# Sorting the edges of a graph kernel with a bitonic network in SBUF instead of two radix passes

**Profile.** One profiled execution on the slowest core, in us unless ns is written; L12 is line 12 of the kernel. 1 busy time (PEld: TensorE's weight loads), 2 busy tenths in 40 slices (PEclk: granted clock), 3 DMA queues, 4 the chain that ended last, 5 costly groups with the idle time before them and its releaser, 6 DMA issues. The chain is left out here.

```text
span 11007.4 us, 100283 instructions
## 1 busy us (share of the span) xinstructions
PE 4483.3 (41%) x19189; PEld 2989.0 (27%) x19189; DVE 5304.6 (48%) x13843; ACT 3141.7 (29%) x7532; POOL 8131.3 (74%) x8194
## 2 busy tenths in 40 slices
PE   5544322122210110555745475556555564547220
PEld 2211121122110110333523353334333343335220
DVE  4444311111118116555955496557755694547219
ACT  5200011111115106112721163115511361117105
POOL 4766577777778776776977788777877697764778
PEclk7655555555555555777967797778877787779555
DMA  1111222222229228223722273226522462239229
GB/s 50 47 49 47 59 65 62 65 59 61 61 64 265 76 66 282 59 59 101 204 63 59 54 215 99 60 59 167 142 60 59 123 186 60 59 82 316 79 65 274
DMA packets 490676, 1123.54 MB, mean 102 GB/s; under 512 B 158705, under 2 KB 235208, under 8 KB 490528
## 3 DMA queue, kind: packets, MB, share of 16 engines
q1 hardware_dynamic: 296096, 773.19, 24.6%
q0 software_dynamic: 194432, 348.81, 12.1%
HBM read 716.35 MB, written 405.08 MB: 102 GB/s over the span
## 5 line engine op out<-in xcount | busy, mean ns | idle before, releaser
L429 POOL DMA_INDIRECT by_low<-row,place_i x392 | 376.3, 960 | 267.4 <-DVE place_i L372 143.0
L429 POOL DMA_INDIRECT by_key<-row,place_i x392 | 375.8, 959 | 189.9 <-issue 127.3
L415 PE MATMUL counts<-equal,notbefore 128*128 128x256 bf16 x784 | 277.9, 377 | 529.8 <-DVE place L366 526.0
L954 POOL DMA_INDIRECT h4rows<-h,h4source_rows x392 | 388.1, 990 | 130.3 <-issue 111.1
L954 POOL DMA_INDIRECT h1rows<-h,h1source_rows x392 | 388.1, 990 | 130.2 <-issue 112.3
L954 POOL DMA_INDIRECT h3rows<-h,h3source_rows x392 | 387.9, 990 | 130.1 <-issue 113.1
L954 POOL DMA_INDIRECT h2rows<-h,h2source_rows x392 | 387.7, 989 | 129.1 <-issue 111.5
L954 POOL DMA_INDIRECT h0rows<-h,h0source_rows x392 | 387.2, 988 | 128.0 <-issue 108.2
L366 DVE CUSTOM_DVE_ANT_0 unused<-equal,counts 128x256 f32<-128x256 bf16 x784 | 298.2, 417 | 116.1 <-PE counts L406 113.1
L756 PE MATMUL fturned<-ident,frows 128*128 128x128 f32 x196 | 54.5, 434 | 694.7 <-DMA frows<-h,fsource_rows 694.7
L986 PE MATMUL h0t_src<-ident,h0rows 128*128 128x128 f32 x196 | 54.6, 434 | 630.2 <-DMA h0rows<-h,h0source_rows 630.2
(11 more groups left out here) (499 smaller groups left out, 20555.6 us busy)
## 6 DMA issues: line engine op xcount, KB each, us to landing
agg_s<-zero SPq DMA_DIRECT2D x50, 500.0 KB
agg_d<-zero SPq DMA_DIRECT2D x50, 500.0 KB
enode<-in_x SPq DMA_DIRECT2D x50, 448.0 KB
eagg_in<-agg_s SPq DMA_DIRECT2D x50, 448.0 KB
h<-eresult SPq DMA_DIRECT2D x50, 448.0 KB
gnode<-h SPq DMA_DIRECT2D x50, 448.0 KB
gagg_in<-agg_d SPq DMA_DIRECT2D x50, 448.0 KB
h<-gresult SPq DMA_DIRECT2D x50, 448.0 KB
```

Source lines behind the costliest of these rows:

```text
L415: nc.tensor.matmul(counts[:, 2 * k + which, 0:DIG], g.notbefore[:, :], equal[:, k, u, :], start=False, stop=False, skip_group_check=True). ...
L429: nc.gpsimd.indirect_dma_start(out=tables[k][:, :], out_offset=bass.IndirectOffsetOnAxis(ap=place_i[:, par, k, u:u + 1], axis=0), in_=row[ ...
L954: nc.gpsimd.indirect_dma_start(out=rows[:, par, k, u, :], out_offset=None, in_=table, in_offset=bass.IndirectOffsetOnAxis(ap=source_rows[: ...
```

**Old kernel.**

| | value |
|---|---|
| time, median of 3 runs | 11011.02 us (11007.88 to 11012.63) |
| span of the profiled execution | 11007.4 us |
| PE (TensorE) busy | 4483.3 us, 41% |
| DVE (VectorE) busy | 5304.6 us, 48% |
| ACT (ScalarE) busy | 3141.7 us, 29% |
| POOL (GpSimd) busy | 8131.3 us, 74% |
| moved by DMA | 1123.54 MB, mean 102 GB/s |

**Reference program.**

```python
def _hconv(x, W, b, src, dst):          # N_NODES = 50000, N_HEDGES = 10000
    x = x @ W
    ones = jnp.ones(src.shape, x.dtype)
    deg_n = jax.ops.segment_sum(ones, src, num_segments=N_NODES)
    deg_e = jax.ops.segment_sum(ones, dst, num_segments=N_HEDGES)
    Dinv = jnp.where(deg_n > 0, 1.0 / deg_n, 0.0)
    Binv = jnp.where(deg_e > 0, 1.0 / deg_e, 0.0)
    he = Binv[:, None] * jax.ops.segment_sum(x[src], dst, num_segments=N_HEDGES)
    out = Dinv[:, None] * jax.ops.segment_sum(he[dst], src, num_segments=N_NODES)
    return out + b
...
x = _layernorm(x + _L0_gnn_ref(x, edge_index, ...), axis=-1)   # two _hconv
x = _layernorm(x + _L1_gnn_ref(x, src, dst), axis=-1)          # x + segment_sum(x[src], dst)
x = _layernorm(x + _L2_gnn_ref(x, edge_index, ...), axis=-1)   # five attention layers over the edges
x = _layernorm(x + _L3_gnn_ref(x, src, dst, edge_weight, ...), axis=-1)
```

**Change tried.**

`count_digits`, both `rank_pass` calls and `second_digit` go. `sort_edges` packs each key and the edge's other end into one 32-bit word that is ordered as a float, for both orders at once (128 partitions x 2 x 256 words), and sorts with a bitonic network of 120 compare steps on VectorE. A compare step is one greater-than over 128 elements per partition, a min and a max over 256 each, and two predicated copies over 128 each, which carry the edge weight of the first order; ScalarE copies the weights to the other buffer ahead of them. Directions are kept by flipping signs between stages. For distances over more than one row, TensorE transposes words and weights into PSUM and back, 14 times. `describe` takes the sorted keys from SBUF, in rows of 256, and its columns no longer go through DRAM. The 50 fills of 500 KB for each of the two tables of sums now lie in `sum_segments` "a" (for the table that "b" writes) and "b" (for the other), one behind the load of flags of each chunk. The diff, cut:

```diff
+def sort_edges(nc, g, dst, src, weight, key, pay, wt):
...
+        word = sb("word", [P, 2, 2, F])
+        w = sb("w", [P, 2, F])
+        swap = sb("swap", [P, F // 2], I32)
...
+        turned = ctx.enter_context(nc.psum_tensor("sort_turned", [P, 4, F], F32))
+        zero = sb("zero", [NP, FILL * D // NP])
...
+        stages_b = {k: range(k - 9, -1, -1) for k in range(9, 16)}
...
+            def link(ins):
+                at[0] += 1
+                ins.then_inc(step, 1)
+                dve.wait_ge(step, at[0])
+
+            def compare(j):
+                old, new = cur[0], 1 - cur[0]
+                x = word[:, old, :, :].rearrange("p a f -> p (a f)").rearrange("p (b two r) -> p b two r", two=2,
+                                                                              r=1 << j)
+                y = word[:, new, :, :].rearrange("p a f -> p (a f)").rearrange("p (b two r) -> p b two r", two=2,
+                                                                              r=1 << j)
+                half = F // (2 << j)
+                u = w[:, old, :].rearrange("p (b two r) -> p b two r", two=2, r=1 << j)
+                v = w[:, new, :].rearrange("p (b two r) -> p b two r", two=2, r=1 << j)
+                m = swap[:, :].rearrange("p (b r) -> p b r", r=1 << j)
+                link(nc.vector.tensor_tensor(m, x[:, 0:half, 0, :], x[:, 0:half, 1, :], ALU.is_gt))
+                nc.vector.tensor_tensor(y[:, :, 0, :], x[:, :, 0, :], x[:, :, 1, :], ALU.min)
+                nc.vector.tensor_tensor(y[:, :, 1, :], x[:, :, 0, :], x[:, :, 1, :], ALU.max)
+                copies[0] += 1
+                dve.wait_ge(weights_copied, copies[0])
+                nc.vector.copy_predicated(v[:, :, 0, :], m, u[:, :, 1, :])
+                link(nc.vector.copy_predicated(v[:, :, 1, :], m, u[:, :, 0, :]))
+                cur[0] = new
+
+            def flip(pattern):
+                old, new = cur[0], 1 - cur[0]
+                return nc.vector.tensor_tensor(word[:, new, :, :], word[:, old, :, :],
+                                               pattern.to_broadcast([P, 2, F]), ALU.mult)
...
+            link(nc.vector.scalar_tensor_tensor(out=code[:, :, :], in0=dist[:, :, :], scalar=128.0, in1=neg[:, :, :],
+                                                op0=ALU.add, op1=ALU.add))
+            halves = word[:, 0, :, :].bitcast(U16)
+            nc.vector.tensor_copy(halves[:, :, 1:2 * F:2], code[:, :, :])
+            nc.vector.tensor_copy(halves[:, 0, 0:2 * F:2], keyf[:, 1, :])
+            link(nc.vector.tensor_copy(halves[:, 1, 0:2 * F:2], keyf[:, 0, :]))
+
+            dve.wait_ge(flips_ready, 1)
+            link(flip(flip_f[:, 0:1, :]))
...
+            for k in range(1, 9):
+                for j in range(k - 1, -1, -1):
+                    compare(j)
+                if k < 7:
+                    old, new = cur[0], 1 - cur[0]
+                    nc.vector.tensor_copy(w[:, new, :], w[:, old, :])
+                    link(flip(flip_f[:, k:k + 1, :]))
+                    cur[0] = new
+                elif k == 7:
+                    old, new = cur[0], 1 - cur[0]
+                    nc.vector.tensor_copy(w[:, new, :], w[:, old, :])
+                    link(nc.vector.scalar_tensor_tensor(out=word[:, new, :, :], in0=word[:, old, :, :],
+                                                        scalar=flip_part[:, 0:1],
+                                                        in1=flip_f[:, 7:8, :].to_broadcast([P, 2, F]),
+                                                        op0=ALU.mult, op1=ALU.mult))
+                    cur[0] = new
+            for k in range(9, 16):
+                old, new = cur[0], 1 - cur[0]
+                turns[0] += 1
+                dve.wait_ge(turned_ready, turns[0])
+                nc.vector.tensor_copy(w[:, new, :], turned[:, 2, :])
+                link(nc.vector.tensor_tensor(word[:, new, :, :].rearrange("p a (h q) -> p (a h) q", q=P),
+                                             turned[:, 0:2, :].rearrange("p a (h q) -> p (a h) q", q=P),
+                                             flip_p[:, k - 9:k - 8, :].to_broadcast([P, 4, P]), ALU.mult))
+                cur[0] = new
+                for j in stages_b[k]:
+                    compare(j)
+                old, new = cur[0], 1 - cur[0]
+                turns[0] += 1
+                dve.wait_ge(turned_ready, turns[0])
+                nc.vector.tensor_copy(w[:, new, :], turned[:, 2, :])
+                link(nc.vector.tensor_copy(word[:, new, :, :], turned[:, 0:2, :]))
+                cur[0] = new
+                for j in range(7, -1, -1):
+                    compare(j)
...
+            def compare():
+                act.wait_ge(step, at[0])
+                nc.scalar.activation(w[:, 1 - cur[0], :], w[:, cur[0], :], ACT.Copy).then_inc(weights_copied, 1)
+                at[0] += 2
+                cur[0] = 1 - cur[0]
...
+            def turn(at, cur):
+                pe.wait_ge(step, at)
+                for a in range(3):
+                    x = w[:, cur, :] if a == 2 else word[:, cur, a, :]
+                    for h in range(2):
+                        t = nc.tensor.transpose(turned[:, a, h * P:h * P + P], x[:, h * P:h * P + P], g.ident[:, :])
+                t.then_inc(turned_ready, 1)
...
-def rank_pass(nc, g, which, digit, pay, counts, tables, shift, fill_table, next_border=None):
...
-            def fill(n):
-                sp.dma_start(fill_table.rearrange("(n p a) f -> n p (a f)", p=NP, a=FILL // NP)[n],
-                             zero[:, :]).then_inc(zeros_stored, 16)
-
-            def body(c, i, par, steady):
-
-                sp.wait_ge(rows_ready, 2 * c + 2)
-                fill(c)
-
-            sp.wait_ge(zero_ready, 1)
-            chunks(sp, body)
-            for n in range(NC, N // FILL):
-                fill(n)
...
-def second_digit(nc, g, tables, digit, pay):
...
-def describe(nc, g, tables, cols):
...
+def describe(nc, g, key, pay, wt):
...
-            for k in range(NCOL):
-                if k in (0, NCOL - 2):
-                    sp.wait_ge(made_ready, 1 if k == 0 else 2)
-                sp.dma_start(cols[k:k + 1, :].rearrange("a (p t) -> (a p) t", t=T),
-                             made[:, k, :]).then_inc(made_stored, 16)
-            sp.wait_ge(made_stored, 16 * NCOL)
-            for k in range(NCOL):
-                sp.dma_start(lines[:, k, :, :], cols[k:k + 1, :].rearrange("a (h q p) -> (a q) h p", h=2, p=P)
-                             ).then_inc(lines_loaded, 16)
...
+            nc.vector.tensor_copy(win[:, :, 1:F + 1], key[:, :, :])
+            nc.vector.memset(outer[:, 0, 0:1], -1.0)
+            nc.vector.memset(outer[:, 1, P:P + 1], -1.0)
+            dve.wait_ge(outer_ready, 1)
+            nc.vector.tensor_copy(outer[:, 0, 1:P + 1], outer_turned[:, 0, :])
+            nc.vector.tensor_copy(outer[:, 1, 0:P], outer_turned[:, 1, :]).then_inc(outer_shifted, 1)
...
-            pe.wait_ge(lines_loaded, 16 * NCOL)
             for n in range(NCOL):
+                pe.wait_ge(made_ready, 2 if n >= CNT_D else 1)
                 if n >= 2:
                     pe.wait_ge(turned_read, n - 1)
                 for h in range(2):
-                    t = nc.tensor.transpose(turned[:, n % 2, h, 0:HALF], lines[:, n, h, :], g.ident[0:HALF, 0:HALF])
+                    t = nc.tensor.transpose(turned[:, n % 2, h * P:h * P + P], made[:, n, h * P:h * P + P],
+                                            g.ident[:, :])
                 t.then_inc(turned_ready, 1)
 
...
+            def fill(n):
+                sp.dma_start(clear.rearrange("(n p a) f -> n p (a f)", p=NP, a=FILL // NP)[n],
+                             zero[:, :]).then_inc(zeros_stored, 16)
+
             def step(c, i, par):
 
                 after(sp, summed, c - 1)
                 sp.dma_start(same[:, par, :], g.flags[flags:flags + 1, bass.ds(c * C, C)].to_broadcast([P, C])
                              ).then_inc(flags_loaded[par], 16)
-
+                if clear is not None:
+                    fill(c)
+
+            if clear is not None:
+                sp.wait_ge(zero_ready, 1)
             steps(sp, step, 0)
+            if clear is not None:
+                for n in range(NC, N // FILL):
+                    fill(n)
+                sp.wait_ge(zeros_stored, 16 * N // FILL)
 
         @block.gpsimd
         def _(pool):
...
-            nc.sbuf_tensor("pay0", [P, T, 4], F32) as pay0,
-            nc.sbuf_tensor("pay1", [P, T, 4], F32) as pay1,
-            nc.sbuf_tensor("digit", [P, 4, T], F32) as digit,
-            nc.sbuf_tensor("border", [P, 4, T], F32) as border,
-            nc.psum_tensor("counts", [P, 4, 512], F32) as counts,
+            nc.sbuf_tensor("key", [P, 2, F], F32) as key,
+            nc.sbuf_tensor("pay", [P, 2, F], F32) as pay,
+            nc.sbuf_tensor("wt", [P, F], F32) as wt,
         ):
-            count_digits(nc, g, dst, src, edge_weight, pay0, digit, border, counts)
```

(160 more changed lines are left out.)

325 lines of the change are left out of this document (70 added, 255 removed).

**Outcome.** Change in run time: -8.4%.

The changed kernel took 10081.89 us (median of 4 runs, 10076.12 to 10091.28) against 11011.83 us for the kernel before: a ratio of 0.9156, 95% interval 0.9143 to 0.9169. The forecast was 10110 us, with a range of 10040 to 10200 us. The profiled execution has a span of 10078.2 us, 929.2 us less than before.

The account below looks back on a forecast made before the run. The prediction took everything before the first gather of "a" (1260.6 us) to lie on the path, with VectorE pacing the new sort. 11011 - 910 + 10 = 10111 us, given as 10110, 8 in 10 between 10040 and 10200 us.

Parts of the forecast that it names:

- All of the replaced work lies on the path: Before the first gather of sum "a": the saving is 1260.6 us less whatever the network and the new describing take.
- "a" begins near 350 us: Start of sum "a" after the new sort and describing: near 350 us instead of 1260.6 us, so about 910 us go.
- 120 compare steps: In the new sort on VectorE: 1.72 us a compare step, 206 us for 120, plus about 14 us for strided operands.
- 14 turns through PSUM: In the new sort: each turn costs some 1.7 us of transposes and about 1.2 us of reading, 41 us in all.
- load, encoding, flips, decoding: Around the network in the new sort: loading, encoding, sign flips and decoding make 40 us.
- barrier and describing: Between the new sort and sum "a": the barrier and the new describing, without its trips through DRAM, take 48 us.
- A price for strided operands: In the network's 22 steps at distance one: strided operands at 500/361 of the cost add about 14 us.
- The fills fit in under "a" and "b": In sums "a" and "b": a fill per chunk, 51 MB of zeros in all, fits in and adds 10 us together.

**Why the prediction was right, and where its terms were off.**

**The main cause.** The kernel became 929 us shorter mainly because 784 indirect scatters are no longer issued before the first sum. The trace of the kernel before shows them one behind the other through both radix passes. With 784 such scatters put back beside the network, and nothing of the ranking, their issue took 1009 us and the kernel 10836 us instead of 10082 us, so their issue accounts for 754 us. A third pass that ranked and scattered nothing took only about 327 us, so the ranking was hidden behind the scatters. It would not have stayed hidden had the scatters alone gone: two such rankings would be some 650 us (an estimate from that run), where the network takes 238 us on VectorE and waits for no landing. Before the first sum, the kernel before needed about 204 us more than the one with the scatters put back: 102 us of counting ahead of the first scatter, 27 us of the rows' trip back from DRAM between the passes (647.4 to 674.2 us), 67 us by which the passes issued more slowly than scatters alone (1076 against 1009 us), and 9 us between the last scatter and the first gather.

**All of the replaced work lies on the path: right.** The prediction took the first gather of the first sum, at 1260.6 us, as the end of all that was to go, since every function ends in a barrier. It moved to 293.8 us, and every stage behind moved with it. The prediction did not say what in that stretch set its length; that is the scatters' issue above.

**"a" begins near 350 us: 56 us too late.** Four terms made that figure, and all four were too large:

| term | predicted, us | measured, us |
|---|---|---|
| 120 compare steps | 220 | 193 (78 x 1.53 + 42 x 1.76) |
| 14 turns through PSUM | 41 | 38 (14 x 2.73) |
| load, encoding, flips, decoding | 40 | 35 (the rest of 293.8) |
| barrier and describing | 48 | 28 |

For three of them the prediction named no row: 1.7 us of transposes in each turn, 40 us around the network, and 48 us for barrier and describing. The traces after show 1.70 us of waiting for the transposes in a turn (23.8 us over 14), 35 us and 28 us.

The first term was the largest miss. The prediction gave each VectorE instruction its whole recorded length, 157 ns fixed and 1.04 ns an element. The lengths themselves came out so (293 ns for 128 elements, 425 ns for 256), but in the network the next instruction starts before the recorded end: a min over 256 elements with a length of 425 ns is followed after 340 ns, a predicated copy over 128 with a length of 290 ns after 200 ns. Only where the next one waits on its semaphore does the whole length count, and about 35 ns more. The Trainium skill, page "Vector Engine (DVE) Microarchitecture Reference", section "Measured stream behaviour on trn2", gives 1.0417 ns a column and about 75 ns an instruction after queue overlap; an estimate by it is 342 and 208 ns for 256 and 128 elements, and the measured 340 and 200 ns agree.

**A price for strided operands: near in sum, wrong in place.** The prediction charged every instruction of the 22 steps at distance one with 500/361, from a row whose operand stepped by 16 bytes. Min, max and greater-than paid nothing at any distance (least and most of 120: 424 and 427 ns for the min). Only the predicated copies did, 290 ns against 430 and 490 ns, and at distance two as well, so 42 steps paid 0.23 us, 10 us in all, where 14 were forecast.

**The fills fit in under "a" and "b": too small.** The prediction added 10 us for 51 MB of zeros, because POOL is bound by its own issue there and the DMA engines were 0.27 busy. The two sums became 30.5 us longer. The mean share misled: a fill written from 125 partitions ran at 132 GB/s with a DMA share of 0.32, about 5/16, and beside such fills the rows of a gather arrived late: from the start of a chunk's last gather to the transposes of its rows it took 7.3 us (median in "a"), against 2.6 us before. With fills of the same size from 128 partitions "a" and "b" took 511.7 and 510.8 us, 3.3 us more than before the change together, the gathers arrived after 2.6 us again, and the kernel took 10048 us. So the term missed the shape of the fills; their bytes cost next to nothing. The Trainium skill (page "DMA: Bandwidth & Descriptors", section "Why a DMA increments its semaphore by 16 and not by 1") says that a DMA is carried by the largest number of engines, up to 16, that divides the slowest dimension of both its access patterns, which is 5 for 125 partitions and 16 for 128. The DMA shares of 0.32 and 1.03 agree.

**The move of the fills was no loss by itself.** Tried alone in the kernel before, it made the radix passes 80 us and the kernel 49 us shorter (10962 us against 11011 us), so the fills had held up the scatters there too; whether in the same way is not shown, as no kernel had fills from 128 partitions in the passes. In the changed kernel this part cannot be told from the network, which took the passes away altogether.

**The errors went both ways.** Against the forecast of 10110 us, 56 us less before "a" and 20 us more in "a" and "b" leave 36; another 7 us are the stages behind, which no part of the change touches: from the first gather of "c" to the end they took 8727.6 us before, 8734.7 us after, and between 8725 and 8742 us in the six other kernels. What sets that spread stays open. That the forecast came within 28 us of the measured time is in part luck, since errors of 56 and 20 us had opposite signs; the range holds without it.

**What to carry to other kernels.**

Count the indirect DMAs of a stage first: at 1.26 to 1.29 us of GpSimd time each in these kernels, hundreds of small row scatters are a stage of their own, and an all-SBUF algorithm with much more arithmetic can beat them. Price chains of VectorE instructions by the distance from start to start in a trace, not by recorded lengths. Write bulk fills from 128 partitions rather than 125 (404 against 132 GB/s here), and judge what fits beside a stage by the engines that a transfer uses, not by the mean DMA share.

**What the runs showed of the hardware.**

- A fill of 512,000 bytes from 125 partitions runs at 131 to 132 GB/s with a DMA share of 0.32; from 128 partitions at 404 GB/s with a share of 1.03.
- An indirect scatter of 128 rows of 16 bytes costs GpSimd 0.96 us busy and 0.30 us of issue, and 1.29 us on average over 784 with nothing else to wait for.
- A predicated copy over 128 elements takes 290 ns and, where the operands' elements lie in runs of one or two with gaps, 430 to 490 ns; tensor_tensor over the same patterns keeps its length.
- Beside fills from 125 partitions the rows of a chunk's last gather in "a" were transposed 7.3 us after its start (median of 49), against 2.6 us beside fills from 128 partitions or none.
- 784 indirect scatters issued by GpSimd beside the network lengthened its 236.3 us, from first to last greater-than, by 3.4 us.
